# A fused transformer block on eight cores: the lead-in written as one woven list, output biases as spare operand rows, normed columns in two PSUM banks

**Profile.** One profiled execution on the slowest core, in us unless ns is written; L12 is line 12 of the kernel. 1 busy time (PEld: TensorE's weight loads), 2 busy tenths in 40 slices (PEclk: granted clock), 3 DMA queues, 4 the chain that ended last, 5 costly groups with the idle time before them and its releaser, 6 DMA issues.

```text
span 3277.8 us, 45651 instructions; the slowest of 8 cores (3235.2 to 3277.8 us)
## 1 busy us (share of the span) xinstructions
PE 2858.4 (87%) x14752; PEld 1275.2 (39%) x14752; DVE 1620.6 (49%) x2826; ACT 1123.8 (34%) x1543; POOL 509.0 (16%) x605
## 2 busy tenths in 40 slices
PE   2556698998989989889988989898999999999898
PEld 1222343434434344334433434343434444443343
DVE  2455355545556354454534436464746455555343
ACT  3435234343443533424322232434233333323110
POOL 2222121110111101111212111121211110201000
PEclk7767898999999999899999999999999999999999
DMA  7687975958669577485868685667575757564863
GB/s 136 144 192 152 209 179 148 238 142 219 191 163 246 125 215 192 136 229 172 218 188 200 182 229 165 187 209 207 186 221 167 211 160 220 161 208 143 248 202 120
DMA packets 213244, 611.34 MB, mean 187 GB/s; under 512 B 24172, under 2 KB 47188, under 8 KB 205976
## 3 DMA queue, kind: packets, MB, share of 16 engines
q10 hardware_dynamic: 103168, 269.14, 29.6%
q1 hardware_dynamic: 86632, 283.00, 27.0%
q0 software_dynamic: 23216, 56.29, 12.2%
HBM read 580.71 MB, written 123.83 MB: 215 GB/s over the span
## 4 chain that ended last, share of the span: by engine, by line
PE 67%; DMA 13%; DVE 10%; issue 5%; ACT 4%; SPq 0%; DVEq 0%; ACTq 0%; POOL 0%; POOLq 0%
PE ps L601 31%; PE ps L624 14%; PE ps L771 9%; DMA sb_W2R<-scr_w 5%; PE ps L837 4%; DMA sb_W1R<-scr_w 3%; PE ps L750 3%; PE ps L807 2%; DMA sb_XL<-dx 2%; ACT sb_PX L1317 2%; DVE sb_ST L924 2%; DMA sb_QSK<-QSK 1%; ACT sb_GR L1359 1%; DVE sb_OT L1064 1%; DMA dx<-sb_XL 1%
## 5 line engine op out<-in xcount | busy, mean ns | idle before, releaser
L601 PE MATMUL ps<-sb_H,sb_W1R 128*128 128x512 bf16 x5504 | 1276.5, 382 | 43.1 <-DVE sb_XR L1096 21.6
L601 PEld LDWEIGHTS ps<-sb_H,sb_W1R 128*128 128x128 bf16 x5504 | 535.3, 99 | 661.9 <-issue 76.3
L624 PE MATMUL ps<-sb_W2R,sb_U 128*128 128x512 bf16 (+1 forms) x2728 | 709.3, 397 | 66.9 <-DMA sb_W2R<-scr_w 33.9
L1207 ACT ACTIVATE sb_GR<-ps,sb_CP 128x512 f32<-128x512 f32 x352 | 241.9, 687 | 891.3 <-PE ps L601 765.3
L1317 ACT ACTIVATE sb_PX<-ps 128x1024 bf16<-128x1024 f32 (+3 forms) x384 | 376.9, 986 | 481.7 <-PE ps L807 427.3
L917 DVE SCALAR_TENSOR_TENSOR sb_U<-ps,sb_CP,sb_GR 128x512 bf16<-128x512 f32 x352 | 259.5, 748 | 405.3 <-PE ps L601 399.4
L624 PEld LDWEIGHTS ps<-sb_W2R,sb_U 128*128 128x128 bf16 (+1 forms) x2728 | 259.2, 101 | 387.5 <-issue 156.1
L771 PE MATMUL ps<-sb_QKV,sb_HT 128*128 128x512 bf16 x1536 | 369.4, 386 | 16.8 <-ACT sb_HT L1262 10.5
L1532 POOL TENSOR_TENSOR sb_SS<-sb_SS,sb_NH 128x8 f32<-128x8 f32 x128 | 210.4, 1644 | 725.3 <-DVE sb_SS L991 721.9
L1040 DVE TENSOR_TENSOR sb_PX<-sb_PX,sb_MASKS 128x256 bf16<-128x256 bf16 (+1 forms) x312 | 133.0, 430 | 373.9 <-ACT sb_PX L1317 371.0
L1513 POOL TENSOR_SCALAR sb_ST<-sb_ST 128x1 f32<-128x1 f32 x128 | 67.7, 529 | 1450.7 <-DVE sb_ST L934 1450.7
(11 more groups left out here) (83 smaller groups left out, 2112.1 us busy)
## 6 DMA issues: line engine op xcount, KB each, us to landing
sb_W1R<-scr_w ACTq DMA_DIRECT2D x320, 512.0 KB, 6.3
sb_W2R<-scr_w ACTq DMA_DIRECT2D x312, 256.0 KB
sb_QKV<-scr_qkv SPq DMA_DIRECT2D x48, 1024.0 KB, 12.6
sb_XL<-dx SPq DMA_DIRECT2D x96, 512.0 KB, 5.6
dxp<-sb_XL SPq DMA_DIRECT2D x64, 512.0 KB, 6.4
sb_XL<-dxp SPq DMA_DIRECT2D x128, 256.0 KB, 10.8
sb_XR<-dxp SPq DMA_DIRECT2D x64, 512.0 KB, 12.0
scr_w<-W POOLq DMA_DIRECT2D x40, 512.0 KB, 10.6
```

Of the source, the lines that this page charges most:

```text
L601: mm = e.matmul(self.bank(b, 0, wide), self.W1R[:, col + dc * per:col + dc * per + wide], self.H2[:, dc * 512:(dc + 1) * 512], start=dc == ...
L624: mm = e.matmul(self.bank(k), self.U[0:rows, c * 512 + k * 128:c * 512 + (k + 1) * 128], self.W2R[0:rows, col:col + 512], start=c == 0, st ...
L1207: e.activation(self.GR[0:hi - lo, (s % 2) * 512:(s % 2 + 1) * 512], self.bank(b, lo, hi), AF.Gelu, bias=self.cp(f"b1g{l}_{s}", lo, hi)).th ...
```

**Starting point.**

| | us |
|---|---|
| median of 3 runs | 3276.03 (3267.66 to 3276.21) |
| the profiled execution, its own time | 3279.51 |
| its span, core 5, the slowest (first to last instruction) | 3277.8 |
| spans of the eight cores | 3235.2 to 3277.8 |
| busy on core 5: PE / DVE / ACT / POOL | 2858.4 / 1620.6 / 1123.8 / 509.0 |
| first matmul of W1 (end of the lead-in) | 322.66 |

**Reference program.**

```python
x = layernorm(x + global_attn(x))        # one head of 64, causal, q/k/v biases; "@ wo + bo" at the end
y = x
for l in range(2):                        # two local layers, LN has gain and bias
    h = shift_token(y)                    # right half of the features comes from the token before
    q, k, v = h @ wqkv[l]                 # 8 heads of 64; l2norm, scales, rotary xpos on q and k
    y = y + local_attention(q, k, v) @ wo[l]     # window 512, looks one window back
    h = layer_norm(shift_token(y), lg[l], lb[l])
    a, g = h @ w1[l] + b1[l]              # 2 x 2730 columns
    y = y + (a * gelu(g)) @ w2[l] + b2[l]
x = layernorm(x + y)
```

**Patch.**

1. **One list for the lead-in.** `number_first` writes all parts of steps -3, -2, -1 into one list `first`, walked by every engine ahead of step 0. `weave(main, other)` deals the groups of `other` evenly between those of `main`. There are four such stretches: the 12 projection groups of tile 0 with the global attention of tile 1; the 16 local units of tile 0 (and `e`) with `z` and `h` of tile 1; the projections of tile 1 with `o` of tile 0 and the global attention of tile 2; the 20 local units of tile 1 with `n` and `b` of tile 0. The W1 conversions are spread in the same list. For this the first three tiles' global attention uses `H2`, banks 0 to 3 and the free `U` instead of `HT`, banks 4 to 7 and `PX`.
2. **Start.** The constants are loaded ahead of the zero rows, waits for them are moved to their first use, the loads of `XR` and the table stand behind the new bias stores, and `load_qkv` stands ahead of the stores of `z`.
3. **Biases.** The three bias rows (bo, b2 of both layers; 3 x 1024 float32) are loaded once, split by DVE into three bf16 parts that sum to the float32 value, and stored by 15 small DMAs into rows 64 to 66 of `WOG` and rows 42 to 44 of the last W2 chunk. `OTG` and `U` get rows of ones there. The adds L944 and L1103 and the loads of `BO` and `B2` are gone; `load_w2` of the last chunk waits for the stores once.
4. **Order of `o`.** `behind(i)` is `i == 0 or i >= 5`: in steps 0 and 5 `o` now stands behind `h` and `q`.
5. **Two banks for `b`.** In all steps the pairs alternate between two banks, so a pair waits for the reading of the pair before the last.

The diff, cut to its core:

```diff
+    def behind(i):
+        return i == 0 or i >= 5
...
-        late, mid = i >= 8, i >= 6
+        late, mid = i >= 8, self.behind(i)
...
+        for group in global_attention(-3):
+            out.extend(group)
+        put(-3, ("tl", 0), ("tb", 0), *all4("gl"))
+        put(-2, ("ql", 0), ("ql", 1))
+        put(-2, ("z", 0), ("z", 1), ("zc", 0), ("zs", 0), ("z", 2), ("zc", 1), ("zs", 1), ("h", 0), ("z", 3),
+            ("zc", 2), ("zs", 2), ("h", 1), ("zc", 3), ("zs", 3), ("h", 2), ("h", 3), ("wl", 0))
+        weave(projections(-2), global_attention(-2) + own(-2, *[[("gl", k)] for k in range(4)]) + casts(0, 6))
+        put(-2, *all4("zl"))
...
+        weave(own(-2, *[[("u", ng + u)] for u in range(na)], [("e", 0)]), chain + casts(6, 12))
+        output = own(-1, *[[("o", k)] + ([("os", k - 1)] if k else []) for k in range(4)], [("os", 3)] + all4("nl"))
+        weave(projections(-1), output + global_attention(-1) + casts(12, 18))
...
+        norm = own(-1, *[[("n", k)] for k in range(4)]) + casts(18, 20) + own(-1, *[[("b", k)] for k in range(4)])
+        weave(own(-1, *[[("u", ng + u)] for u in range(na)], [("e", 0)]), norm + casts(20, 22))
...
-        if k:
-            q.wait_ge(S["nev"], (j, 2 * k - 1))
+        if k >= 2:
+            q.wait_ge(S["nev"], (j, 2 * k - 3))
...
-                mm = e.transpose(self.bank16(4)[:, d * 512 + r * 128:d * 512 + (r + 1) * 128],
+                mm = e.transpose(self.bank16(self.bbank(i, k))[:, d * 512 + r * 128:d * 512 + (r + 1) * 128],
...
-        rows = 128 if c < HCH - 1 else HLAST
+        rows = 128 if c < HCH - 1 else HLAST + 3
...
-        e.tensor_tensor(x, x, self.BO[:, :], ALU.add).then_inc(S["zb"].sem, S["zb"].step((t, k)))
-        q.wait_ge(S["zb"], (t, k))
...
-        e.tensor_tensor(x, x, self.B2[:, :], ALU.add).then_inc(S["xb"].sem, S["xb"].step((i, k)))
...
+        for part, k, i in self.first:
+            self.scalar_part(e, q, i, part, k)
+        for n in range(4):
+            self.load_w1(load, q, 0, n // 2, n % 2)
...
+    def store_biases(self, load, q):
+        S = self.S
+        q.wait_ge(S["pads"], "zero")
+        for x in range(3):
+            q.wait_ge(S["bp"], ("part", x))
+            load("bo", "all", self.WOG[64 + x:65 + x, :], self.BP[x][0:1, :])
```

More of the change, by code:

```diff
@@ L306, in parts1 @@
             out += [("ol", k - 2)] if z and o and k >= 2 else []
-            out += [("gc", k)] if g and i < 0 else []
             out += [("g", k)] if g else [("-", k)] if z else []
@@ L322, in parts1 @@
             out += [] if a else [("os", 3)]
-        out += [("xl", k) for k in range(4)] if 0 <= i <= NT else []
+        out += [("xl", k) for k in range(4)] if i <= NT else []
         if a:
@@ L331, in parts1 @@
                 k = n // 2 - (1 if late else 0)
-                if n % 2 == 1 and 0 <= k < 4 and i >= 0:
-                    out += [("xb", k)] + ([("rb", k), ("ol", k)] if late and o else [])
+                if late and o and n % 2 == 1 and 0 <= k < 4:
+                    out += [("rb", k), ("ol", k)]
         if mid and o and a:
@@ L372, in parts2 @@
         if nxt:
-            out += [("tb", 0)] + ([("ql", 0), ("ql", 1)] if i > FIRST else [])
+            out += [("tb", 0), ("qn", 0), ("qn", 1)]
         if i == 6:
@@ L394, in number_units @@
             self.base[i] = n
-            n += sum(p == "u" for p, _ in self.parts2(i))
+            n += sum(self.counts(i))
             g, z, a, o = self.has(i)
-            for kind, t in ((("g", i + 3),) if g else ()) + ((("h", i + 2),) if a else ()):
+            uses = ((("g", i + 3),) if g else ()) + ((("h", i + 2),) if a else ())
+            for kind, t in uses if i >= 0 else uses[::-1]:
                 for k in range(4):
@@ L476, in zbank, with gbank, rbank, obank @@
     def zbank(self, i, k):
-        return 4 if self.has(i)[0] else 4 + 2 * (k % 2)
+        if i == -1:
+            return 2
+        return 4 if self.has(i)[0] and i >= 0 else 4 + 2 * (k % 2)
+    def gbank(self, i):
+        return 6 if i >= 0 else 2
+    def rbank(self, i, kind, k):
+        if i < 0:
+            return 2 + k % 2
+        return 6 + k % 2 if kind == "g" else self.HBANK[k]
+    def obank(self, i, k):
+        return 6 - 2 * (k % 2) if i >= 0 else 2 - 2 * (k % 2)
+    def bbank(self, i, k):
+        return (4 if i >= 0 else 2) + k % 2
     def bank(self, b, lo=0, hi=128):
@@ L508, in tensor @@
         q.wait_ge(M["cst"], "all")
-        for i in range(FIRST, LAST):
+        for part, k, i in self.first:
+            self.tensor_part(e, q, i, part, k)
+        for i in range(LAST):
             for h in range(HALVES):
@@ L658, in tensor_z @@
         S, t = self.S, i + 2
-        step = 1 if self.has(i)[0] else 2
-        if k < step:
+        step = 1 if self.has(i)[0] and i > -2 else 2
+        if k < step and i == -1:
+            q.wait_ge(S["gev"], (1, 3))
+        elif k < step and i >= 0:
             self.free_after_w2(q, i - 1)
-        else:
+        elif k >= step:
             q.wait_ge(S["zad"], (t, k - step, 1))
@@ L665, in tensor_z @@
         q.wait_ge(self.M["wog"], "all")
+        q.wait_ge(self.M["bo"], "all")
         q.wait_ge(S["pads"], "all")
@@ L1266, in scalar_gq @@
         S, s = self.S, self.S["gqe"]
+        b = 4 if t > 2 else 0
+        q.wait_ge(self.M["cf"], "all")
         q.wait_ge(S["gqm"], t)
@@ L1386, in gpsimd @@
                 self.cast_qkv(cast, 0, w, half)
-        e.memset(self.VG.rearrange("p (k c) -> p k c", k=32)[:, :, 64:128], 1.0).then_inc(z.sem, z.step("all"))
-        e.memset(self.VL.rearrange("p (k c) -> p k c", c=192)[:, :, 64:128], 1.0).then_inc(z.sem, z.step("all"))
-        for i in range(FIRST, LAST):
+        last = None
+        for part, k, i in self.first:
+            if part == "cw":
+                if last is not None:
+                    q.wait_ge(*last)
+                self.cast_w1(cast, 0, k // 2, k % 2)
+            elif part == "u":
+                last = S["sc"], self.base[i] + k
+            elif part == "q":
+                last = S["qm"], (i + 2, k)
+            self.pool_part(e, q, i, part, k)
+        for i in range(LAST):
             for h in range(HALVES):
@@ L1544, in sync @@
             self.load_z(load, q, FIRST, k)
+        for nm, dst in (("CPAK", self.CP[:, :]), ("BVB", self.BVB[:, :])):
+            load("cf", "all", dst, D[nm])
+        load("bx", "all", self.BX, D["BIAS"])
+        load("cb", "all", self.QSK.rearrange("p (l c) -> p l c", l=2), D["QSK"].rearrange("l p c -> p l c"))
         q.wait_ge(S["zero"], "row")
```

604 lines of the change are left out of this document (343 added, 261 removed).

**Effect.** Change in run time: -2.8%.

The kernel after takes 3187.76 us as the median of nine runs (3165.94 to 3611.43), the kernel before 3276.12 us over ten. The ratio of undisturbed runs is 0.9716, interval 0.9675 to 0.9756: 93 us less, where 108 were forecast. (Some executions are longer on one die whatever the kernel; the ratio leaves them out, the median doesn't.) The profiled execution took 3172.05 us, with a span of 3170.5.

The account below looks back on a forecast made before the run. Up to 322.66 us chains of hops with nothing saturated, behind it PE, DMA second. From the 3279.5 us profiled, -56 - 10 - 33 - 9 = -108 gives 3171.5, 3168 as median; range 3118 to 3225.

Parts of the forecast that it names:

- lead-in: Everything ahead of the first W1 matmul: that matmul at 266 us instead of 322.66, minus 56 us.
- step 0: o behind q removes a 15.21 us PE wait, but DMA caps phase 1 at about 125 us: minus 10.
- two banks for `b`: End of each step: a free second bank saves 2.2 of PE's 2.65 us wait, 15 times, minus 33 us.
- step 5: o's 9.57 us wait goes, as its reload gets some 50 us more behind h and q: minus 9.
- bias adds behind the lead-in: DVE's bias adds removed in the steps: 0 us, bounds -12 and 0, since no large PE wait ends there.
- A: Stretch with projections of tile 0 and global attention of tile 1: 55 us, 41 if fully hidden.
- B: Stretch with local units of tile 0 and z and h of tile 1: 50 us, 31 if fully hidden.
- C: Stretch with projections of tile 1, o of tile 0, global attention of tile 2: 62 us, 42 fully hidden.
- D: Stretch with local units of tile 1 and n and b of tile 0: 44.5 us.
- the W1 load: End of the lead-in: step 0 waits 6 to 14 us for W1's loads, issued behind the whole list; 9 taken.
- group count: Lead-in summed group by group: 280 us to the first W1 matmul; called pessimistic at the seams, so 266 was taken.
- nothing overlaps, or the DMA engines set the pace: Rival, chance 0.20, 3215 us: woven lead-in work runs serially, only 13 us gained, or DMA share stays at 0.78.

Follow-up runs that it names:

- table_behind_z: Kernel after with GpSimd's rope-table multiply behind z and h of tile 0; one profiled execution, no ratio: first W1 matmul at 299.3 us.
- lead_in_not_woven: Kernel after with each stretch's second list put behind the first instead of between its groups; ratio to the kernel before 0.9911, first W1 matmul at 331.1 us.
- no_w1_conversions: Kernel after without 20 of the 22 W1 conversions of the first layer; ratio to the kernel before 0.9675, first W1 matmul at 296.5 us.
- banks_only: Kernel before with only the transposes of b alternating between banks 4 and 5; ratio to the kernel before 0.9877.
- order_of_o_only: Kernel before with only o put behind h and q in steps 0 and 5 too; ratio to the kernel before 0.9997.
- w1_loads_early: Kernel after with ACT's four first W1 loads ahead of its first b part; ratio to the kernel before 0.9746, first W1 matmul at 287.2 us.
- conversions_spread_again: Second series: kernel after with table multiply behind z, first W1 loads ahead of b, W1 conversions spread 8, 4, 8, 2; ratio to the kernel before 0.9650.

**Why the forecast held, point by point.**

The time lies in the range and the sign is right, but one term of the sum was twice too large, one gain did not come, and one term that was set at nothing wasn't nothing.

| step | forecast | measured, mean of 8 cores (two executions) |
|---|---|---|
| lead-in | -56, first W1 at 266 | -25.5 and -28.1, at 303.8 and 301.3 |
| step 0 | -10 | -14.3 and -13.3; `o`'s order alone -8.3 |
| two banks for `b` | -33, 2.2 a step, 15 times | -30.3 in steps 1 to 15 alone; 2.18 at the stall, 14 times |
| step 5 | -9 | -5.5 and -1.5, as its neighbours; the order alone +4.6, scatter 5 |
| bias adds behind the lead-in | 0 (-12 to 0) | -6 in waits of PE, of `z` alone; sums -11 (of `z`) and -20 (both), scatter 17 |
| sum | -108 | -105.0 and -82.5; by the ratios -93 and -81 |

**The lead-in is where the forecast failed**: W1 starts 38 us later than forecast in the mean (30.5 us of gain missing, as the mean start before was 329.4 and not 322.66). Ahead of `q` the gain is 29 us of the 34 forecast. Behind it, the step that failed is the overlap of the woven stretches: 207 us were forecast from `q` to W1 and 237 came, 4 more than before. On core 4 its stages can be laid beside the count: 38 forecast and 36.97 measured to the first `z`; 21 and 29.36; A 55 and 60.76; B 50 and 47.68; C 62 and 73.73; D 44.5 and 44.30; the W1 load 9 and 13.57. The group count, 280, was 26 us short, and 14 more went when I took 266 because the count seemed pessimistic at the seams; nothing in the rows bore out that discount.

- `z` and `h`, +8: I had followed PE, DVE, ACT and SP through this stage and not GpSimd, whose list has the table's multiply in front of `z`'s power. It waits for a load behind the stores that the change adds; I had costed those 15 DMAs as lying under the global attention. This cost the 10.20 us of DVE's wait. But table_behind_z shows that only 2.5 of it could be had at `q` (4.5 at W1, which repeats to 2.5), since the QKV load that I had put at "just holds" then comes last.
- A and C, +6 and +12: their price was too low. Against the unwoven list the weave hid 6 us in each, where the forecast had 13 and 12. In C the trace of the kernel after shows single hops of 2.09 for a row block, 3.34 for `o`, 4.78 for `VG`, and PE's groups at 3.40 to 3.62 us among those at 1.89, at a granted clock of 0.80 for the stretch and 0.77 in A, where the projections of the kernel before were granted 0.93. I took the 1.89 us of a matmul group in the earlier trace rows as fixed; in the woven stretches some take nearly double.

PE's timeline in C, kernel after:

```profile
187.75 6.52 PE L865 MATMUL ps<-sb_WO,sb_OT 128*128 128x512 bf16 x16 [3.34 <-DVE sb_XL L1125]
...
202.96 0.61 PE L807 MATMUL ps<-sb_IDENT,sb_HB 128*128 128x128 bf16 x8 [2.09 <-ACT sb_HB L1373]
...
206.56 3.62 PE L892 MATMUL ps<-sb_QKV,sb_HT 128*128 128x512 bf16 x8
...
225.52 0.61 PE L927 MATMUL ps<-sb_QTG,sb_KTG 64*128 64x512 bf16 x2 [4.78 <-DVE sb_VG L1117]
226.06 3.59 PE L892 MATMUL ps<-sb_QKV,sb_HT 128*128 128x512 bf16 x8
```

- The W1 load, +4.6: the wait for which the forecast gave 6 to 14 us is there, with 15.20 us on PE (13.5 to 16.6 on the eight cores). Its mechanism was right, and its size just beyond the far end.

Among the rivals the lead-in came out nearest to "nothing overlaps, or the DMA engines set the pace" (-13), yet neither of its reasons holds. Overlap is there (15 us in A to C against lead_in_not_woven), and behind `q` DMA doesn't set the pace (no_w1_conversions). The unwoven start, 331.1, is 21 us later than the serial count of 310 in that rival. Most of it is what every kernel with the new list has, `q` 7 to 8 us later than the 59 counted, and the wait of 10.4 us for the QKV load of tile 1, for which that count had nothing.

**Step 0**: the 15.21 of the earlier trace rows is gone, and the wait near W2's first load is there, 8.2 us of 9.48, as forecast. What came on top is in the main the second bank, which works in this step too (-3.6 in banks_only) and which I had not counted; the two parts alone make 11.9 of the 14.3 and 13.3.

**Two banks**: the mechanism, the place and the size at the stall were right (2.2 forecast, 2.18 and 0.47 left). The count was not: the earlier trace rows has 14 waits and I took 15, and one of the 14 is in step 0. The slower matmuls that go with the stall were not in the forecast, so that the sum is as near as it is (-30.3 of -33) by luck. Steps 9 to 14 of the kernel after gained 3.9 and 3.0 us each in the two executions.

**Step 5**: the wait went and the step did not get shorter by it. In order_of_o_only what is late next is x's reload, with DVE's queue behind it. I had asked what was late next for the banks and for the lead-in, and here only whether `o`'s reload had slack enough. In the kernel after, without that add, the step still gained no more than its neighbours; why is open.

**Bias adds**: the zero was wrong by 6 us, inside the bounds given. I had reasoned that no large wait of PE ends at them. Small ones do, and under another name: the wait ends at L949, right behind the add. The rest of the -11 and -20 is not told from scatter. The other way in which an add in an in-order queue can cost, by the transfer that it waits for, is seen at L1103 with the new order of `o`, and is 2.1 us in the kernel before, in the mean. The four adds in front of `q` in the lead-in were in the forecast as part of the 5.02 us pitch.

So the errors cancelled in part: in the mean of the two executions the lead-in was forecast 29 us too good, step 0 by 4 and steps 1 to 15 by 11 too poor, which makes -94 of -108. That the sum is so near is luck in this measure: the largest term was off by half.

**What to carry to other kernels.**

When two stages are woven into one list, follow every engine's queue through the new order, GpSimd's and the DMA queues' too, and price the first wait of each; that nothing is saturated doesn't make the hops hide each other. Look first at what the old order hides already: the work that is woven in anew may have stood in a wait before. Before a cost is set at nothing because the bottleneck never waits for that instruction, look at what the instruction itself waits for: it holds back all that stands behind it. And take the length of a lead-in from all cores and of a step from two executions, before a few microseconds of either are ascribed to an edit.

**What the runs showed of the hardware.**

- The four loads of x's rows (sb_HB) by GpSimd's queue, behind two conversions issued 3.3 us before them, took 30.5 to 33.8 us from issue to landing in w1_loads_early, and 27.0 to 33.7 in the kernel after (core 4 of both). In conversions_spread_again, behind one conversion issued 2.8 us before, they took 5.6 to 9.4. The four W1 loads that ACT issued ahead of them in w1_loads_early took 16.1 to 40.9.
- A group of eight matmuls takes 1.89 us at the upper of PE's two clock levels and 3.4 to 3.6 at the lower. The lower one comes in stretches in which PE waits: B of the kernel after, PE busy 21.57 of 47.68 us, was granted 0.59, A and C, busy 41.51 of 60.76 and 51.62 of 73.73, were granted 0.77 and 0.80. It comes even behind one stall of 2.65 us, in a step granted 0.98 as a whole, in 17 of 40 cases. So where a wait goes, up to a matmul group's 1.6 us may go with it.
- Twenty conversions of 512 KB fewer, with DMA shares of 0.24 to 0.50 in place of 0.75 to 1.00, made the lead-in 7 us shorter.
